# Five small strided loads added on ScalarE's queue at the start of an eight-core four-layer graph network

## The diff under test

Right after the load of the small constants, ScalarE's queue issues five more loads into a new tile, `touched`. Each has 128 pieces of 32 bytes, one to a partition: the first eight elements of every second row of wk, wq, wv3 and wv, and of every eighth row of the adjacency. Nothing computes with `touched`. SyncE waits at the very end for the five loads too, beside the stores.

```diff
@@ -165,6 +165,7 @@
         den = sb("den", [P, NB])
+        touched = sb("touched", [P, 5, 8])
         esi = sb("esi", [P, NB])
@@ -177,7 +178,7 @@
-        stored = sem("stored")
+        stored, touch_read = sem("stored"), sem("touch_read")
@@ -355,6 +356,7 @@
             graph()
+            sp.wait_ge(touch_read, 16 * 5)
             sp.wait_ge(stored, 16 * len(STORES))
@@ -479,6 +481,9 @@
             act.dma_start(small[:], small_d).then_inc(small_loaded, 16)
+            for k, rows in enumerate((Wk_d, Wq_bq_d, wv3T_d, WvT_d, adjT_d)):
+                step = rows.shape[0] // P
+                act.dma_start(touched[:, k], rows.rearrange("(p s) n -> p s n", s=step)[:, 0, 0:8]).then_inc(touch_read, 16)
```

## What the kernel has to compute

```python
h = relu(layernorm(x));  x = x + L0(h, adj, Wq, bq, Wk, bk, Wv, bv)
h = relu(layernorm(x));  x = x + (adj @ h) @ w1
h = relu(layernorm(x));  x = x + relu(concat([h, (adj @ h) / max(sum(adj), 1e-6)]) @ W2.T)
h = relu(layernorm(x));  x = x + L3(h, adj, Wv, bv, aw, ab, Wk, bk)

# L0, x is (1024, 256) and adj (1024, 1024) for each core
weight = adj * exp((h @ Wq.T + bq) @ (h @ Wk.T + bk).T)
L0 = (weight / sum(weight, axis=-1)) @ (h @ Wv.T + bv)
# L3
e = leaky_relu(sj[None, :] + si[:, None] + ab, 0.2)      # sj, si: columns of (h @ Wv + bv) @ aw
T = adj * exp(e);  T = T / sum(T, axis=-1)
L3 = relu(h @ Wk[0] + (T @ h) @ Wk[1] + (T @ T @ h) @ Wk[2] + sum(bk))
```

## Baseline

| | |
|---|---|
| time, median of 2 runs | 206.72 us (205.29 to 208.14) |
| profiled execution, its time | 205.67 us |
| its span, slowest core | 203.9 us (all cores 202.4 to 203.9) |
| TensorE matmuls | 198.6 us busy, 97% |
| VectorE | 129.9 us, 64% |
| ScalarE | 99.0 us, 49% |
| GpSimd | 62.1 us, 30% |
| bytes moved by DMA | 14.38 MB in 9456 packets |

### Profiler output for the unedited kernel

The page is one execution under the profiler, slowest core; times in us unless marked ns, Lnnn a source line. Parts: engine busy times, 40 slices in busy tenths (PEclk is TensorE's granted clock), DMA queues, the critical chain, the costliest instruction groups (busy, mean ns, idle before and its releaser), DMA issues.

```text
span 203.9 us, 3527 instructions; the slowest of 8 cores (202.4 to 203.9 us)
## 1 busy us (share of the span) xinstructions
PE 198.6 (97%) x1288; PEld 181.8 (89%) x1288; DVE 129.9 (64%) x314; ACT 99.0 (49%) x217; POOL 62.1 (30%) x120
## 2 busy tenths in 40 slices
PE   7899999999999999999999999999999999999993
PEld 7799889999989998888889999999989999988883
DVE  3474695298795967328573214988669899530972
ACT  2265869634668902422654220448899995130000
POOL 1444900000083006945279500754000000077000
PEclk9988999999999999999999999999999999999999
DMA  4979932000000570890020015000210000000041
GB/s 116 243 118 281 351 115 45 2 0 0 3 2 0 139 250 0 196 309 11 3 103 0 3 19 186 3 2 0 52 43 12 0 3 2 0 3 0 0 154 51
DMA packets 9456, 14.38 MB, mean 71 GB/s; under 512 B 728, under 2 KB 4448, under 8 KB 9440
## 3 DMA queue, kind: packets, MB, share of 16 engines
q1 hardware_dynamic: 9296, 14.16, 24.3%
q10 hardware_dynamic: 144, 0.01, 0.1%
HBM read 13.11 MB, written 1.05 MB: 69 GB/s over the span
## 4 chain that ended last, share of the span: by engine, by line
PE 91%; DMA 3%; DVE 1%; POOL 1%; SPq 1%; issue 1%; ACT 0%; DVEq 0%; POOLq 0%
PE ps L949 26%; PE ps L951 26%; PE ps L950 26%; PE ps L1042 6%; PE ps L1044 3%; DMA wq_raw<-wq_bq_dram 3%; PE ps L970 2%; PE ps L916 1%; POOL rstd L377 1%; SPq L288 0%; PE ps L942 0%; PE ps L924 0%; POOL nmr L379 0%; ACT h L494 0%; DVE u L774 0%
## 5 line engine op out<-in xcount | busy, mean ns | idle before, releaser
L494 ACT ACTIVATE h<-x,nmr,rstd 128x256 f32<-128x256 f32 x24 | 14.4, 614 | 26.1 <-POOL nmr L379 26.1
L375 POOL TENSOR_SCALAR ve<-mv 128x1 f32<-128x1 f32 x24 | 5.3, 220 | 70.2 <-DVE mv L671 69.1
L949 PE MATMUL ps<-r,a_hi 128*128 128x258 f32 (+1 forms) x72 | 20.7, 288 | 0.0
L950 PE MATMUL ps<-r,a_hi 128*128 128x256 f32 x72 | 20.4, 283 | 0.0
L951 PE MATMUL ps<-r,a_lo 128*128 128x258 f32 (+1 forms) x72 | 20.3, 281 | 0.0
L1042 PE MATMUL ps<-r,a_hi 128*128 128x512 f32 x56 | 19.7, 395 | 0.0
L829 DVE TENSOR_TENSOR p_work<-p_work,adj_in 128x512 f32<-128x512 f32 x16 | 11.2, 708 | 11.0 <-ACT p_work L587 10.9
L950 PE MATMUL ps<-r,p_hi 128*128 128x256 f32 x64 | 18.1, 283 | 0.0
L949 PE MATMUL ps<-r,p_hi 128*128 128x258 f32 x64 | 18.1, 283 | 0.0
L949 PE MATMUL ps<-r_hi,a_hi 128*128 128x258 f32 x64 | 18.1, 282 | 0.0
L951 PE MATMUL ps<-r_hi,a_lo 128*128 128x258 f32 x64 | 18.0, 282 | 0.0
(11 more groups left out here) (152 smaller groups left out, 623.3 us busy)
## 6 DMA issues: line engine op xcount, KB each, us to landing
adj_in<-adjT_dram SPq DMA_DIRECT2D x13, 512.0 KB, 11.4
x_in<-x_dram SPq DMA_DIRECT2D x4, 256.0 KB, 4.9
adj_x<-adjT_dram SPq DMA_DIRECT2D x2, 512.0 KB, 9.6
wk_raw<-wk_dram SPq DMA_DIRECT2D x2, 256.0 KB, 5.8
w_raw<-w_dram SPq DMA_DIRECT2D x1, 512.0 KB, 5.6
wk_raw<-wk_dram SPq DMA_DIRECT2D x1, 512.0 KB, 7.0
adj_m<-adjT_dram SPq DMA_DIRECT2D x1, 512.0 KB, 9.7
si<-si_row SPq DMA_DIRECT2D x2, 256.0 KB, 3.8
```

Source lines behind the costliest of these rows:

```text
L375: gp.tensor_scalar(ve[:, j:j + 1], mv[:, j, 1:2], LN_EPS, 1.0, ALU.add, ALU.mult).then_inc(ve_done, 1)
L494: sc.activation(h[:, (q - 1) % HRING], src[:, j], ACT.Relu, bias=nmr[:, j:j + 1], scale=rstd[:, j:j + 1]).then_inc(h_done, 1)
L949: mm(out, a_hi_, b_hi, start=first, stop=False)
L950: mm(out[:, 0:b_lo.shape[-1]], a_hi_, b_lo, start=False, stop=False)
```

## A guess before measuring

The prediction took TensorE to bound the kernel after 10 us, so changed loads act only on the head. From about 205.9 us it took 0.4 for the stall and 0.3 for the clock: 205.2 us, range 203.3 to 207.5.

## Timing with the edit

New time over old: 1.0038, so close to no change.

The changed kernel took 207.46 us (median of 35 runs), the kernel before 206.19 us (median of 34 runs beside them). The ratio is 1.0038, with a 95% interval of 1.0019 to 1.0058: a slowdown of about 0.8 us, small but beyond the scatter. The profiled execution has a span of 204.4 us on its slowest core, against 203.9 us before.

A forecast was written before the change was run, and what follows sets the result against it.

The forecast's parts named there:

- what early touches give: Loads at the head: touches pay part of each tensor's first access earlier, wq lands sooner; half the 0.92 us stall, 0.4 us, regained.
- the engines' time: DMA engines, first 30 us: 640 more packets at 13 ns each take 8.5 us in all, 0.5 us of each engine.
- The clock term: TensorE, 13.3 to 17.0 us: slow products lose 1.6 us, which may shrink or move without the stall; 0.3 us counted.
- ScalarE's own delay: ScalarE's queue at the head: five issues take 2.1 us and push the table load, costing nothing given a 4.05 us wait.
- within 2%: Whole kernel: time changes by no more than 2% either way, chance 0.90.
- The way to the other side: Head loads: 640 packets and their first accesses land wq 1 us later, slow clock stretched as much again, giving 207.7 us.

## Looking back

### Why the prediction was wrong

The prediction was a gain of 0.7 us, to 205.2 us; the change lost about 0.8 us instead (ratio 1.0038, 1.0019 to 1.0058, median 207.46 us).

**The main cause.** The small pieces, read in the first microseconds beside the loads of wk and wq, make wq land later, and TensorE stands for wq. The start of the product of wk and wq moved from 8.84 to 9.12 us (medians of eight cores). Cores with a full clock took 202.90 us, against about 202.60 for the kernel before on three other chips; with both kernels on one chip the difference was 0.43 us. With the same five loads issued at 69 us the kernel was at its old level (-0.01 us on the full-clock cores), and with 16 pieces in each load instead of 128 too (+0.02 us). So it is neither the five issues nor the tile nor the last wait, but the pieces' presence at that moment.

**The step that failed: what early touches give.** The prediction read the dip to 42 and 105 GB/s after the first rows of x as partly the price of a first access to each tensor, and took half of TensorE's stall of 0.92 us, 0.4 us, as regained. Nothing was regained. The dip stayed (136 and 74 GB/s on the slowest core after the change). Touching wk and wq alone, the case in which such a price would show best, made the kernel slower by 0.8% (0.4 to 1.2%), with 0.23 us on the full-clock cores. Touching only weights that are loaded near 80 us cost 0.20 us, no more than that. The touches had little lead: those of wk and wq were issued 0.6 us ahead of the loads and took 2.7 and 4.3 us to land. So the runs show that touches at this moment give nothing back; whether a first access has a price, and what makes the dip, stays open.

**The cost left out of the sum: the engines' time.** The prediction put the 640 pieces at 13 ns each, 0.5 us of each DMA engine. The trace shows 10 ns for a packet of that queue, so about 0.4 us. But the prediction gave this cost no term in its sum, and no reason for that. It is of the size of the delay, though it is not the law of it: 640 pieces cost 0.30 and 0.43 us in two sets of runs, 1280 cost 0.33 us, 2560 cost 0.24 us, and 128 (the adjacency alone) 0.09 us, each with a standard error of 0.05 to 0.07. By the ratio the 2560 pieces were not cheaper than the 640 (1.0078 against 1.0056 on one chip), so the flattening is seen in the full-clock spans alone.

The two queues share the engines all the while: in the changed kernel, between 4 and 9 us, a core's engines served on average 73 to 126 packets of ScalarE's queue in each microsecond beside 146 to 242 of SyncE's. The Trainium skill, "DMA: Bandwidth & Descriptors", section "Queues, rings and completion order", says that each DMA engine goes round robin between the queues that have work for it and drains a whole packet from one, typically some 9 to 17 descriptors, before it switches. The shared service in the trace agrees with the going round; the size of a turn is not seen in it. But turns do not explain the flattening. With 2560 pieces the engines had served 2190 packets of ScalarE's queue until 9 us, 1.2 us of each engine, against 804 packets and 0.5 us with 640 pieces, and wq was no later (start of the product 9.07 against 9.12 us). How the pieces set the landing of wq stays open.

**The clock term rested on a link that the traces do not show.** The prediction counted 0.3 us for a stretch at the lower clock that would shrink with the stall. The stall grew and the stretch stayed: on the slowest core of the changed kernel the products took 0.21 us instead of 0.12 until 17.4 us, instead of 17.0. But the stretch does not hang on the stall either. With the five loads issued at 69 us, one core did not wait for wq at all and had a granted clock of 0.65 from 14 to 18 us, with TensorE busy throughout; a core of the changed kernel that waited 1.47 us kept 1.00. Over seven profiled executions 8 of 22 cores with a wait under 0.5 us had a slowed stretch, and 1 of 8 with a wait of 1.2 us or more. So nothing here shows that a shorter stall would have given the 0.3 us back.

A core with such a stretch takes about 204.5 us where one without takes 202.9, and the slowest core is the metric. In the runs of the changed kernel that the ratio compares, 32% of the cores had one. It was 20 to 31% for the kernel before on three other chips, so that difference alone is not clear. The mean of the slowest core's span is 205.0 us for the changed kernel and 204.1 to 204.5 us for the kernel before on those chips. Of this difference 0.3 us is the delay that every core shows; the rest would be the draw of slowed cores.

With a larger stall more cores are slowed: touching only wv3, wv and the adjacency put the start of the product at 9.96 us, and 55% of the cores were slowed against 31% before on that chip. In its profiled execution one core worked 0.78 us of three, and the clock then stood at 0.58 for four. That is no rule either: with four pieces to a partition one core waited 1.96 us for wq, worked 0.86 us of the same three, and kept 1.00.

**What held.** ScalarE's own delay cost nothing: the table load moved from 1.16 to 3.58 us, and ScalarE was still 1.52 us early. The change stayed within 2%. The way to the other side was told rightly in kind, wq later by the packets ahead of it, and given as the less likely one; its 1 us was two to three times what came.

**What stays open.** Three of the five loads together (wv3, wv and the adjacency, 384 pieces) cost 0.60 us, more than all five. The adjacency alone cost 0.09 us. Neither the count of pieces nor the spread of the adjacency explains that, and wv3 and wv were not touched without the adjacency.

### What to carry to other kernels

Small loads that nothing needs are not free because their bytes are few: 20 KB in 640 pieces, in the microseconds in which the first products wait for a load, cost 0.3 to 0.4 us, and at 69 us nothing. A low transfer rate at the start of a kernel is no proof of a price that an early touch can pay; try the touch of the awaited tensor alone before a gain is counted. A cost that one has worked out (here 0.5 us of every engine) belongs in the sum. Where the slowest of eight cores is the metric and cores differ by a clock that falls on some, the spans of the cores at full clock show tenths of a microsecond that the total hides.

### What the runs showed of the hardware that was not expected

- Small packets of 16 or 32 bytes took 9 to 10 ns of a DMA engine each, and four times as many of them, 1.5 us of every engine, did not put the first product later than the first 640 did (9.07 against 9.12 us, and 0.24 against 0.30 to 0.43 us on the full-clock cores).
- The granted clock fell to 0.65 from 14 to 18 us on a core whose TensorE had not waited for wq at all, and stayed at 1.00 on one that had waited 1.47 us.
- A wait of TensorE of 2.2 us was followed by a granted clock of 0.58 from 10 to 14 us on one core, and a wait of 1.96 us by 1.00 on another.
- The five issues on ScalarE's queue took 0.45 us each, and a table load that stood behind them waited for the last of them.
